# Two-layer graph network on eight cores: the self-loop terms on TensorE, the norm shift on GpSimd, and two fp32 pairs of chunks a block

### Which function is being tuned?

```python
h = relu(layernorm(x))                          # x: 4096 x 128, adj: 4096 x 4096
inv_deg = 1.0 / (sum(adj, axis=1) + beta)
x = x + inv_deg[:, None] * (adj @ h + beta[:, None] * h) @ kernel + bias
h = relu(layernorm(x))
m = h @ W_msg + b_msg
gates = sigmoid((m @ W_q) @ (m @ W_k).T / sqrt(128) + gate_bias) * adj * adj
u = relu(concat([h, gates @ m]) @ W_upd + b_upd)
x = x + layernorm(u) * ln_gamma + ln_beta
```

### Which lines change?

The diagonal: ScalarE now writes `diag(beta)` for the four chunks of a block into a buffer of its own, and four fp32 matmuls of 128 columns at the head of each block's sums add `beta * h`; the degrees get beta in a small VectorE add. The adjacency tile is no longer written. The norm's shift is computed by GpSimd. The low part of the messages' transpose is taken from PSUM in one operation, and its fp32 copy shares the buffer of `node_b`. Units 14 and 15 of every block from 1 on are native; unit 0, which VectorE split in gated blocks, goes to GpSimd.

```diff
-NATIVE = {0: range(UNITS), 1: (0,)}
-
-LO_ON_VECTOR_GATED = (0, 3, 7, 11)
+NATIVE = {b: range(UNITS) if b == 0 else (14, 15) for b in range(BLOCKS)}
+
+LO_ON_VECTOR_GATED = (3, 7, 11)
...
-        msgt_f = sb("msgt_f", [P, W])
+        msgt_f = node_b
...
-        g_hi = sb("g_hi", [P, F], F32R)
-        g_lo = sb("g_lo", [P, F], F32R)
+        g_hi = q_hi[:, 0:F]
+        g_lo = q_hi[:, F:2 * F]
         ident = sb("ident", [P, P])
+        diagonal = sb("diagonal", [P, QUAD, P])
...
-            if k // 2 == b:
-                eng.wait_ge(diagonal_set, b + 1)
...
             def neighbour_sums(b, k):
 
                 dst = agg_ps[:, b % 2, :]
-                if k == 0 and b >= 2:
-
-                    pe.wait_ge(msg_ready, b - 1)
                 unit = (b, k)
                 for i in range(PAIR):
                     c = k * PAIR + i
-                    start, stop = c == 0, c == CHUNKS - 1
+                    start, stop = False, c == CHUNKS - 1
...
+            def add_diagonal(b):
+
+                if b >= 2:
+                    pe.wait_ge(msg_ready, b - 1)
+                pe.wait_ge(diagonal_ready, b + 1)
+                pe.wait_ge(h_ready, group_of(b * QUAD) + 1)
+                for a in range(QUAD):
+                    mm = pe.matmul(sub(agg_ps[:, b % 2, :], a), msg[:, b * QUAD + a, :], diagonal[:, a, :], start=a == 0,
+                                   stop=False)
+                mm.then_inc(diagonal_used, 1)
...
-                    pe.wait_ge(msgt_copied, 2 * e)
+                    pe.wait_ge(msgt_split, e)
...
+                    if k == 0:
+                        add_diagonal(b)
                     neighbour_sums(b, k)
...
+            def set_diagonal(b):
+
+                if b:
+                    act.wait_ge(diagonal_used, b)
+                for a in range(QUAD):
+                    c = b * QUAD + a
+                    scale_op = act.activation(diagonal[:, a, :], ident[:, :], ACT.Identity, scale=cols_sb[:, c:c + 1])
+                scale_op.then_inc(diagonal_ready, 1)
...
-                    act.wait_ge(msgt_ready, e)
-                if e == 1:
-                    act.wait_ge(own_updated, 1)
+                    act.wait_ge(msg_turned, e)
...
+                if e == 0:
+                    act.wait_ge(own_updated, 1)
+                else:
                     act.wait_ge(msgt_split, e)
                 act.activation(msgt_f[:, :], scr[:, :], ACT.Identity, bias=B_MSG).then_inc(msgt_copied, 1)
                 act.activation(block_cols(msgt_hi, e), scr[:, :], ACT.Identity, bias=B_MSG).then_inc(msgt_copied, 1)
...
-                    act.wait_ge(native_used, len(NATIVES))
+                act.wait_ge(native_used, max(n for n, (b, k) in enumerate(NATIVES) if k // 2 == e) + 1)
...
+                    if k == ACT_DIAGONAL and b < LAST:
+                        set_diagonal(b + 1)
...
-            def layer_shift(n, ln):
-                dve.wait_ge(rstd_ready, n + 1)
-                dve.scalar_tensor_tensor(out=ln[4], in0=ln[1][:, :, 0], scalar=-1.0, in1=ln[3], op0=ALU.mult,
-                                         op1=ALU.mult).then_inc(shift_ready, 1)
...
-            def set_diagonal(b):
-
-                landed(dve, b * QUADS + b)
-                for a in range(QUAD):
-                    at = sub(adj[:, (b * QUADS + b) % RING, a, :], a)
-                    c = b * QUAD + a
-                    i = dve.scalar_tensor_tensor(out=at, in0=ident[:, :], scalar=cols_sb[:, c:c + 1], in1=at,
-                                                 op0=ALU.mult, op1=ALU.add)
-                i.then_inc(diagonal_set, 1)
...
+            def inverse_degrees(e, sums):
+
+                dve.tensor_tensor(inv_deg[:, :], sums, cols_sb[:, e * QUAD:(e + 1) * QUAD],
+                                  ALU.add).then_inc(degrees_summed, 1)
+                dve.wait_ge(degrees_summed, e + 1)
+                dve.reciprocal(inv_deg[:, :], inv_deg[:, :]).then_inc(inv_ready, 1)
+                dve.wait_ge(inv_ready, e + 1)
...
             def message_t_lo(e):
                 dve.wait_ge(msgt_copied, 2 * (e + 1))
-                dve.tensor_tensor(block_cols(msgt_lo, e), msgt_f[:, :], block_cols(msgt_hi, e).bitcast(F32),
-                                  ALU.subtract).then_inc(msgt_split, 1)
+                dve.scalar_tensor_tensor(out=block_cols(msgt_lo, e), in0=scr[:, :], scalar=B_MSG,
+                                         in1=block_cols(msgt_hi, e).bitcast(F32), op0=ALU.add,
+                                         op1=ALU.subtract).then_inc(msgt_split, 1)
...
-            def inv_std(n, ln):
+            pool.wait_ge(consts_ready, 2)
+            def inv_std(n, ln, shifted):
                 rows_n = ln[2].shape[1]
                 pool.wait_ge(stats_ready, n + 1)
-                pool.tensor_tensor(ln[2], ln[1][:, :, 1], eps[:, 0:rows_n], ALU.add).then_inc(eps_added, 1)
+                pool.tensor_scalar(ln[2], ln[1][:, :, 1], LN_EPS, None, ALU.add).then_inc(eps_added, 1)
+                if shifted:
+                    pool.tensor_scalar(ln[4], ln[1][:, :, 0], -1.0, None, ALU.mult).then_inc(mean_negated, 1)
                 pool.wait_ge(eps_added, n + 1)
                 pool.tensor_tensor(ln[3], ln[2], minus_half[:, 0:rows_n], ALU.pow).then_inc(rstd_ready, 1)
+
+            def normaliser(n, ln):
+                inv_std(n, ln, True)
+                pool.wait_ge(rstd_ready, n + 1)
+                pool.wait_ge(mean_negated, n + 1)
+                pool.tensor_tensor(ln[4], ln[4], ln[3], ALU.mult).then_inc(shift_ready, 1)
...
-                        inv_std(LN_FIRST + b - 1, LN_BLOCK)
-            for first in (LN_FIRST + LAST, LN_END):
-                for half in range(2):
-                    inv_std(first + half, ln_half(half))
+                        normaliser(LN_FIRST + b - 1, LN_BLOCK)
+            for half in range(2):
+                normaliser(LN_FIRST + LAST + half, ln_half(half))
+            for half in range(2):
+                inv_std(LN_END + half, ln_half(half), False)
```

More of the change, by code:

```diff
@@ L45 @@
 GROUPS = len(GROUP_SIZE)
-GROUP_MAX = max(GROUP_SIZE)
 X_AFTER_QUAD = {0: (1, 2), 1: (3,), 2: (4,), 3: (5,)}
@@ L62 @@
 X_STATS_AT = {1: 3, 3: 4, 5: 5}
-X_SHIFT_AT = {1: 2, 2: 3, 4: 4, 6: 5}
 PE_G, ACT_G_HI, DVE_G_LO = 3, 7, 11
 WARM_UP = 16
-(PE_PROJECT, PE_TURN, PE_MESSAGE, PE_MSG_TURN, PE_OWN, PE_QUERY) = 1, 9, 11, 13, 14, 17
+(PE_PROJECT, PE_TURN, PE_MESSAGE, PE_MSG_TURN, PE_OWN, PE_QUERY) = 1, 9, 11, 13, 12, 17
 (ACT_SUMS, ACT_DEG, ACT_RELU, ACT_TURNED, ACT_MSG, ACT_MSG_OUT, ACT_OWN, ACT_Q_HI) = 3, 1, 11, 14, 16, 18, 19, 21
-(DVE_DEG, DVE_RESIDUAL, DVE_SHIFT, DVE_MSGT_LO, DVE_Q_LO) = 1, 5, 7, 17, 20
+(DVE_DEG, DVE_RESIDUAL, DVE_MSGT_LO, DVE_Q_LO) = 1, 5, 17, 20
 POOL_RSTD = 7
 DVE_OWN = 15
+ACT_DIAGONAL = 8
 ACT_LOAD = 3
@@ L150, in gnn_kernel @@
         B_MSG = cols_sb[:, CHUNKS:CHUNKS + 1]
-        g_hi = sb("g_hi", [P, F], F32R)
-        g_lo = sb("g_lo", [P, F], F32R)
+        g_hi = q_hi[:, 0:F]
+        g_lo = q_hi[:, F:2 * F]
         ident = sb("ident", [P, P])
+        diagonal = sb("diagonal", [P, QUAD, P])
         ones = sb("ones", [P, 1])
-        minus_half = sb("minus_half", [P, GROUP_MAX])
-        eps = sb("eps", [P, GROUP_MAX])
+        minus_half = sb("minus_half", [P, max(GROUP_SIZE)])
         stats_sb = sb("stats_sb", [P, QUAD, 6])
@@ L191, in gnn_kernel @@
         eps_added = sem("eps_added")
+        mean_negated = sem("mean_negated")
         rstd_ready = sem("rstd_ready")
@@ L200, in gnn_kernel @@
         g_lo_ready = sem("g_lo_ready")
-        diagonal_set = sem("diagonal_set")
+        diagonal_ready = sem("diagonal_ready")
+        diagonal_used = sem("diagonal_used")
+        degrees_summed = sem("degrees_summed")
         deg_added = sem("deg_added")
@@ L492, in last_project @@
                 if half == 0:
-                    pe.wait_ge(msgt_copied, 2 * LAST)
+                    pe.wait_ge(msgt_split, LAST)
                 else:
@@ L530, in epilogue @@
                     query()
-            pe.wait_ge(consts_ready, 3)
+            pe.wait_ge(consts_ready, 2)
             pe.wait_ge(ident_ready, 1)
@@ L643, in message_copy @@
                 act.wait_ge(msgt_ready, e + 1)
-                if e:
-                    act.wait_ge(msg_turned, e)
+                if e == 0:
+                    act.wait_ge(own_updated, 1)
+                else:
                     act.wait_ge(msgt_split, e)
@@ L691, in epilogue @@
                     query_hi()
+            act.wait_ge(cols_landed, 16)
+            act.wait_ge(ident_ready, 1)
+            set_diagonal(0)
             for g in range(GROUPS):
@@ L698, in _ @@
             act.wait_ge(rows_landed, 16)
-            act.wait_ge(cols_landed, 16)
             for b in range(BLOCKS):
@@ L719, in _ @@
             act.wait_ge(split_used, len(SPLIT))
+            act.wait_ge(native_used, len(NATIVES))
             act.wait_ge(projected, LAST)
@@ L762, in _ @@
```

(41 more changed lines are left out.)

### What did one profiled run look like?

The page is one execution under the profiler, slowest core; times in us unless marked ns, Lnnn a source line. Parts: engine busy times, 40 slices in busy tenths (PEclk is TensorE's granted clock), DMA queues, the critical chain, the costliest instruction groups (busy, mean ns, idle before and its releaser), DMA issues.

```text
span 346.9 us, 3639 instructions; the slowest of 8 cores (345.0 to 346.9 us)
## 1 busy us (share of the span) xinstructions
PE 296.8 (86%) x1159; PEld 206.7 (60%) x1159; DVE 307.9 (89%) x420; ACT 203.6 (59%) x265; POOL 270.1 (78%) x136
## 2 busy tenths in 40 slices
PE   7769969998888988899879987599979988849992
PEld 7323428766655666677747775367855765626661
DVE  1687989999999999999999999999999999992733
ACT  3244635864787727876388662757487756464541
POOL 2477979999799984999889997697897997970202
PEclk9898996999999999899989999789999999978998
DMA  7999999898987997799879998587865787600000
GB/s 181 287 325 334 291 299 341 299 266 245 268 252 205 261 302 227 215 268 249 282 212 256 263 268 241 183 243 224 272 241 180 263 318 245 242 0 0 2 0 30
DMA packets 11970, 78.76 MB, mean 227 GB/s; under 512 B 1456, under 2 KB 1712, under 8 KB 2736
## 3 DMA queue, kind: packets, MB, share of 16 engines
q1 hardware_dynamic: 10944, 72.23, 68.0%
q10 hardware_dynamic: 1008, 6.31, 6.4%
HBM read 78.27 MB, written 0.26 MB: 226 GB/s over the span
## 4 chain that ended last, share of the span: by engine, by line
DVE 58%; issue 15%; PE 14%; DMA 7%; ACT 3%; SPq 1%; POOL 1%; DVEq 0%; ACTq 0%
DVE deg_ps L807 25%; DVE tile_lo L818 13%; DMA x<-in_x 5%; DVE deg_ps L804 5%; DVE adj L790 5%; PE gate_agg_ps L478 4%; DMA adj<-in_adj_t 2%; PE agg_ps L398 2%; DVE stats_sb L768 2%; DVE gate_adj L861 2%; DVE x L829 2%; DVE deg_sb L812 1%; PE agg_ps L378 1%; PE agg_ps L379 1%; PE agg_ps L382 1%
## 5 line engine op out<-in xcount | busy, mean ns | idle before, releaser
L994 POOL TENSOR_TENSOR tile_lo<-adj,tile_hi 128x1024 fp32r<-128x1024 f32 x84 | 229.0, 2758 | 19.8 <-ACT tile_hi L607 19.7
L607 ACT ACTIVATE tile_hi<-adj 128x1024 fp32r<-128x1024 f32 x111 | 114.0, 1053 | 72.4 <-DVE adj L790 37.9
L807 DVE TENSOR_TENSOR deg_ps<-deg_ps,adj 128x1024 f32<-128x1024 f32 x112 | 137.3, 1226 | 3.6
L382 PE MATMUL agg_ps<-tile_lo,h_hi 128*128 128x512 f32 x222 | 92.6, 417 | 25.4 <-DVE tile_lo L818 15.6
L378 PE MATMUL agg_ps<-tile_hi,h_hi 128*128 128x512 f32 x222 | 97.7, 440 | 0.0
L379 PE MATMUL agg_ps<-tile_hi,h_lo 128*128 128x512 f32 x222 | 89.0, 401 | 0.0
L382 PEld LDWEIGHTS agg_ps<-tile_lo,h_hi 128*128 128x128 f32 x222 | 43.0, 194 | 48.8 <-DVE tile_lo L818 21.1
L818 DVE TENSOR_TENSOR tile_lo<-adj,tile_hi 128x1024 fp32r<-128x1024 f32 x27 | 52.5, 1944 | 0.0
L379 PEld LDWEIGHTS agg_ps<-tile_hi,h_lo 128*128 128x128 f32 x222 | 43.4, 195 | 12.3 <-issue 3.9
L378 PEld LDWEIGHTS agg_ps<-tile_hi,h_hi 128*128 128x128 f32 x222 | 43.3, 195 | 10.6 <-issue 3.9
L398 PE MATMUL agg_ps<-adj,msg 128*128 128x512 f32 x68 | 33.8, 652 | 5.8 <-DVE adj L790 2.4
(11 more groups left out here) (111 smaller groups left out, 318.3 us busy)
## 6 DMA issues: line engine op xcount, KB each, us to landing
adj<-in_adj_t SPq DMA_DIRECT2D x66, 1024.0 KB, 6.7
gate_adj<-in_adj_t ACTq DMA_DIRECT2D x6, 1024.0 KB, 7.8
x<-in_x SPq DMA_DIRECT2D x4, 256.0 KB, 9.0
x<-in_x SPq DMA_DIRECT2D x2, 512.0 KB, 18.9
w_sb<-in_weights SPq DMA_DIRECT2D x1, 384.0 KB, 9.2
rows_sb<-in_rows SPq DMA_DIRECT2D x1, 256.5 KB, 12.7
out<-node_a SPq DMA_DIRECT2D x2, 128.0 KB, 1.8
cols_sb<-in_cols ACTq DMA_DIRECT2D x1, 16.5 KB, 3.1
```

The lines of the kernel that those rows point to most:

```text
L382: return pe.matmul(dst, w_hi, m_lo, start=False, stop=stop)
L607: act.activation(tile_hi[:, tile_slot(unit), :, :], adj_unit(b, k), ACT.Copy).then_inc(hi_ready, 1)
L807: dve.tensor_tensor(deg_ps[:, :, :], deg_ps[:, :, :], here, ALU.add).then_inc(deg_added, 1)
L994: pool.tensor_tensor(tile_lo[:, s, :, :], adj_unit(b, k), tile_hi[:, s, :, :].bitcast(F32), ALU.subtract).then_inc(lo_pool_ready, 1)
```

### How fast was the old version?

| what | value |
|---|---|
| time, median of 3 runs | 350.66 us (350.37 to 353.57) |
| the profiled execution: its span | 346.9 us (cores 345.0 to 346.9); its own time was not recorded apart |
| busy: TensorE / VectorE / ScalarE / GpSimd | 86% / 89% / 59% / 78% |
| VectorE's share of the chain that ended last | 58% (TensorE 14%, DMA 7%) |
| granted TensorE clock, mean of each core | 0.948 to 0.966 |
| first degree sum (L804) of blocks 2 to 7 starts at | 80.2, 121.6, 158.9, 196.4, 236.8, 275.6 us |
| `tile_lo` of one unit on GpSimd (L994) | x84, 2.758 us |
| starts of a split chunk's three matmuls in a dense stretch (287.31 to 287.99 us) | 0.68 us for the three |
| ScalarE idle before `tile_hi` (L607), ended by VectorE's diagonal (L790) | 37.9 us in all |

### Faster or slower?

Faster: a run takes 5.4% less time than it did.

The changed kernel takes 331.52 us (330.80 to 332.16, 4 runs) against 350.51 us (350.03 to 353.57, 4 runs) for the kernel before: ratio 0.9455, interval 0.9409 to 0.95. That is 19 us less.

A forecast was written before the change was run, and what follows sets the result against it. VectorE was taken to bound the blocks, with TensorE and GpSimd next. From 350.7 us, minus 20 (six gated blocks), minus 2 (block 1), plus 3 (clock), gave about 332 us, between 323 and 341 with 8 chances in 10.

The forecast's parts named there:

- VectorE leaves the path: Gated blocks: VectorE, busy 36.9 of 37.5 us, loses about 7 us a block and its waits for the diagonal.
- The messages' low part: VectorE, each block: this operation falls from 2.6 us to about 0.7, like other 512-column operations with a PSUM source.
- The diagonal as a wait: Blocks 2 to 6: two exceed 40 us because ScalarE and everything behind it waited for the diagonal; these waits go.
- TensorE is next, at about 34 us a block: Gated blocks: TensorE's some 32 us, plus 0.7 for four native chunks and about 1 for the diagonal's matmuls.
- 35.7 us a block: Six gated blocks: this length against 39.1 us, with in-order bubbles between TensorE and GpSimd, saving 20 us.
- GpSimd, which was to be nearly equal: Gated blocks: 11 low parts at 2.76 us, plus about 1.8 us of normaliser, make 32 to 33 us.
- The native pairs, priced as a small loss on TensorE and a gain on GpSimd: Gated blocks: four native chunks add 0.7 us to TensorE; GpSimd makes 11 low parts for 12.
- The forecast's way to "slower": Load ring of five: native tiles return late, loads lag 1.5 us or more each block, 358 us; slower by over 1%: 0.03.
- The low part of unit 0, priced at 1.9 us: VectorE, each block: one low part leaves it, saving 1.9 us of its about 7.
- 3 us given back to a lower clock: Whole kernel: a busier TensorE may be granted less clock than the 0.95 seen, costing 3 us.

### Why was the prediction right?

The forecast was 332 us and faster; measured were 331.52 us. The mechanism held: VectorE leaves the path. That the number is so close is in part luck, as several terms missed and nearly cancelled. The sum was 20 us less in six gated blocks, 2 less in block 1, nothing in block 0 and the tail, 3 back for a lower clock. On the slowest core of the profiled executions (346.9 and 330.4 us) blocks 2 to 6 gave 13.0 us where that sum has 17, block 7 and the tail gave 5.6 where it has 3.4, and blocks 0 and 1 together lost 2.1 where it has a gain of 2. The mean granted clock rose.

**VectorE leaves the path: right, and this is the main cause.** The forecast was that VectorE, which paced the kernel, loses about 7 us of a block. Its busy time in a gated block fell from 38.3 us (mean of five) to 30.6 us. With only the diagonal, the shift and the messages' low part taken from VectorE, and the old split of units, the kernel took 326.7 us, 24 us less than the 350.5 of before. That is more than the full change gives. How it divides among the three was measured only for the diagonal (below); the shift and the low part were not put back alone.

**The messages' low part: right.** Its time was to fall from 2.6 us to about 0.7; with one operand read from PSUM it took 0.74.

**The diagonal as a wait: right that it costs, wrong on where.** The forecast said that ScalarE's wait for the diagonal, written by VectorE, made two blocks longer than 40 us. In the kernel before, the blocks of 41.4, 37.3, 37.5, 40.4 and 38.8 us have 5.3, 8.0, 5.7, 9.0 and 0 us of this wait: it stands in short blocks too, and does not by itself tell the long ones. Putting the diagonal alone back on VectorE cost 4.6 us (336.1 us) and brought back 10.0 us of ScalarE's waits on the slowest core, in a kernel where VectorE was busy in 81% of the span. VectorE's added work (18 us in all) was not tested apart from the waits.

**TensorE is next, at about 34 us a block: right for the quick cores.** In each pair of neighbouring cores one ends early and one late. A quick core has blocks of 34.0 to 34.7 us with 33.6 busy, and with the gate tile loaded only once a block took 33.2 to 33.4 us from block 4 on, all of it TensorE. On the slowest core, which is the time, TensorE is busy in 33.9 of 36.5 us and waits for the rest.

**35.7 us a block "with in-order bubbles between two nearly equal engines": the size right, the cause wrong.** Over blocks 2 to 6 the slowest core had 36.5 us a block, the quick one 33.7, against 39.1 before. GpSimd, which was to be nearly equal, needs 29.5 to 30.7 and not 32 to 33: its low parts took 2.57 us on average, where the forecast has 2.76. What lengthens the slow core's blocks is the loads. One core of each pair 0-1, 2-3, 4-5, 6-7 was 7.1 to 13.4 us behind the other in the four runs. With five of the 72 loads of 1 MB left out (the tile for the gates, loaded once) it was at most 6.9 us, and the time fell by 13.6 us to 317.9 us. With the same loads and only ScalarE's wait for the gate tile put one unit later nothing was gained (330.8 us), so the wait was where the shortage showed and not its cause. The Trainium skill, HBM Reference, section Specifications (TRN2), says that the two cores of a pair share the memory's bandwidth: about 425 GB/s for a core that streams alone, about 358 for each when both do. The trace agrees only in part: in the burst of loads that opens the second gated block the quick cores 0 and 2 moved 358 and 320 GB/s over 12 us, their slow partners 1 and 3 325 and 298 over 13.4 us. None is above 358 over such a stretch (single slices of 0.8 us on core 0 reach 481), but the shares are not equal. That the shared bandwidth is what holds the slow core back fits these numbers and is not shown. Why one core of a pair stays behind for the whole run is not shown.

**The native pairs, priced as a small loss on TensorE and a gain on GpSimd: the step that failed.** On top of VectorE's relief the new assignment of units (the native pairs, and unit 0 on GpSimd) costs 4.9 us: 326.7 us without, 331.5 with it. Without it GpSimd sets a pace of 34.9 us in most blocks and the cores end 4.7 to 8.9 us apart; with it they end 13.8 to 16.4 us apart, and in the profiled executions the quick cores gain 4 us and their slow partners lose 7. The forecast's way to "slower", that native tiles go back to the loads only when TensorE has used them, is seen in the trace. The load queue waits 41 to 45 us in five pieces for the native matmuls, the longest 8.5 to 10.1 us by core; on the slowest one the transfers fall to nothing for some 5 us in the piece looked at, and a burst follows. It was real, but all in all it cost 5 us and not 26. The stops alone are not the loss: with five loads left out they were all still there (41 to 43 us), yet the kernel took 317.9 us. And with the old assignment and all loads it took 326.7 us. That it takes the stops and the full traffic together is the reading of these runs; the old assignment with the five loads left out was not run, and the native pairs were not tested apart from unit 0.

**The low part of unit 0, priced at 1.9 us: too little.** The group's mean mixes operations that ran beside a busy GpSimd with ones that did not. Those at the head of the block took 3.1 to 3.2 us, and once they had gone to GpSimd and the native pairs had taken work from it, the low part of unit 3 fell from 2.3 to 2.9 us to 1.2. VectorE's low parts so took 4.4 us less in a block. Hence the new assignment of units alone, in the kernel before, gave 15.3 us (335.3 us) where it looked like 2 us of VectorE's work a block.

**3 us given back to a lower clock: wrong.** The mean granted clock of the cores was 0.948 to 0.966 before and 0.964 to 0.993 after (the slowest core: 0.948 and 0.964), though TensorE is busy in 90% of the span and not 86%. On the slowest core it fell five times before the tail, each time while TensorE stood idle, or just after it had, for 1.6 to 2.1 us. In one of these places TensorE was held up from 137.8 us on: it stood idle for 1.5 and 1.7 us, was granted half its speed, 1.2 of 2.4 GHz, from about 142.7 us, stood idle once more for 1.0 us, and was back at full speed at 149.5 us. From the stretches view:

```profile
139.00:145.00 6.00, 3.00 (x9) 1.59 (x9) 3.04 (x3) 6.00 (x12) 4.88 (x3) 0.81 0.66 249
145.00:149.50 4.50, 4.50 (x13) 3.62 (x14) 4.36 (x4) 3.32 (x6) 4.50 (x2) 0.50 0.72 229
149.50:155.00 5.50, 5.50 (x22) 3.70 (x20) 3.78 (x4) 3.36 (x5) 5.50 (x3) 1.00 0.73 216
```

Matmuls start 0.43 us apart in the middle row and 0.23 in the last. So the clock fell with stalls and not with load; that fewer stalls are the reason of the higher mean was not tested.

### What carries over to other kernels?

Once the pacing engine is relieved, price each remaining part of a change against the next bound and not against the old one: here the new assignment of units was worth 15 us alone and minus 5 on top of the rest. An operation's mean over a kernel hides where it stands; take the duration at the place that goes. When work is given to an engine that holds an input buffer longer, look at the load queue's waits and at the spread between the cores, since the slowest core is the time. Look at the same waits on a quick core before you call one the cause: the stops of the queue were there on both kinds.

### What did the runs show of the hardware?

A VectorE operation with both inputs in SBUF, 128x1024 in fp32, took 1.21 us when it began while GpSimd was idle and 3.16 us beside GpSimd's own subtraction; the 512-column one took 2.87 us on average in four gated blocks with both inputs in SBUF, and 0.74 in the form that reads one from PSUM. The Trainium skill, SBUF — State Buffer, section "SBUF: two separate sides", says that such a VectorE operation and a GpSimd operation that reads SBUF take a shared port pair in turn, each for its whole length, so that the later one waits. The trace agrees: 3.16 us is one operation of 1.2 us and some 2 us of waiting, less than one GpSimd operation of 2.4 to 2.8 us.

Two neighbouring cores with the same program and the same amount of data ended 7.1 to 13.4 us apart in the changed kernel, and either of them could be the later one. With five 1 MB loads fewer they ended 0.1 to 6.9 us apart, with the old assignment of units 0.2 to 7.5.
